# A two-layer adaLN block with a selective scan: four chunks of 256 tokens, LayerNorms with tokens on partitions, another input chain

## What was changed

- The 512-token chunk becomes two chunks of 256, so there are 64 ticks of 256 tokens instead of 48 of mixed sizes. A chunk's sum over states needs one `y` bank, and the two banks take turns. Each piece of 256 tokens now belongs to a chunk of its own.
- A LayerNorm's centring matmul now has the tokens as its stationary side, so its result has tokens on the partitions. ScalarE squares it with an accumulated sum for each token, GpSimd adds epsilon and takes the root, VectorE multiplies by it, and TensorE transposes the result back. The sums of squares on TensorE and the separate copy to `xc` are gone, as is GpSimd's addition in the first LayerNorm behind the scan.
- The convolution's weight rows come as one row, spread over the partitions by TensorE against ones and multiplied with W_in on VectorE instead of GpSimd. The product of W_x and W_dt, the product of W_out with the centring matrix, and the modulation's remaining ten columns are made later in TensorE's order; the next chunk's centring no longer stands between the parts of the first convolution.
- The rows of B of the first four states of the first chunk come from TensorE and ScalarE (`b_first`); the others still go through DRAM, with six buffers instead of four.
- TensorE runs 20 matmuls on ones around the start of the input chain.
- The places of all steps are new (two lines are shown; the rest of the two lists is left out).

```diff
-CHUNKS = [(0, 256), (256, 512), (768, 256)]
+CHUNKS = [(0, 256), (256, 256), (512, 256), (768, 256)]
 NC = len(CHUNKS)
 TMAX = max(n for _, n in CHUNKS)
 
-RESTS = [(0, 0, 256), (1, 256, 256), (1, 512, 256), (2, 768, 256)]
+RESTS = [(0, 0, 256), (1, 256, 256), (2, 512, 256), (3, 768, 256)]
...
-SPREADS = 4
+SPREADS = 6
 PRODS = 4
 PAIRED = [0] * NC
 DBU_AHEAD, DA_AHEAD = 3, 1
+FIRST = 4
+STATES = 512 // CHUNKS[0][1]
+WARM = 6
...
+    ("E", "in_centre", (-4.5, 2.5, 4.667, 27.5)), ("S", "in_square", (-8.5, 1.5, 4.5, 41.75)),
+    ("G", "in_root", (-9.5, 5.333, 5.667, 41.5)), ("V", "in_scale", (-3.5, 8.333, 8.667, 46.667)),
...
+        def y_bank(c, k):
+
+            return y[(k + c) % 2] if TMAX <= 2 * P else y[k]
+
+        def y_of(c, j, d):
 
             at = (j % 2) * DI + d * P
-            return y[j // 2][:, at:at + P]
+            return y_bank(c, j // 2)[:, at:at + P]
...
-                sp.dma_start(x_in[:, n:L], x[:, n:L]).then_inc(ld["x1"], 16)
                 sp.dma_start(W3[:], w3s).then_inc(ld["w3"], 16)
-                for k in range(NS * NC):
+                for k in range(FIRST, NS * NC):
                     c, n, t0, T = tick_of(k)
-                    if n == 0:
+                    if n == (0 if c else FIRST):
...
+                def warm(n):
+
+                    for _ in range(n):
+                        nc.tensor.matmul(da[1][:, 0:P], ones[:], ones[:], start=True, stop=True)
+
+                def prepare_conv():
+
+                    pe.wait_ge(ld["rows"], 16)
+                    for d in range(ND):
+                        nc.tensor.matmul(conv_p[d][:], ones[0:1, :], conv_row[:, d * TAPS * P:(d + 1) * TAPS * P],
+                                         start=True, stop=True).then_inc(s["rows_p"], 1)
...
-                    if c:
+                    if TMAX > 2 * P and c:
                         pe.wait_ge(s["y"], pairs_before(t0))
+                    elif c > 1:
+                        pe.wait_ge(s["y"], pairs_before(CHUNKS[c - 1][0]))
...
-                def variance(name, squares, T):
+                def centred(name, pairs, T):
 
                     o = take(pe, name)
                     for j in range(T // P):
-                        last = nc.tensor.matmul(o[:, j:j + 1], squares[:, j * P:(j + 1) * P], mean, start=True, stop=True)
+                        for k, (x_of, rows) in enumerate(pairs):
+                            last = nc.tensor.matmul(o[:, j * P:(j + 1) * P], x_of[:, j * P:(j + 1) * P], rows,
+                                                    start=(k == 0), stop=(k == len(pairs) - 1))
                     filled(last, name)
...
-                        last = nc.tensor.transpose(o[:, j * P:(j + 1) * P], roots[:, j:j + 1].to_broadcast([P, P]), ident)
+                        last = nc.tensor.transpose(o[:, j * P:(j + 1) * P], tokens[:, j * P:(j + 1) * P], ident)
                     filled(last, name)
...
+                    elif kind == "b_first":
+                        pe.wait_ge(s["bc_f"], 1)
+                        o = take(pe, name)
+                        for k in range(STATES):
+                            row = i * STATES + k
+                            last = nc.tensor.matmul(o[:, k * T:(k + 1) * T], ident[0:NS, row:row + 1].to_broadcast([NS, P]),
+                                                    bc_f[0:NS, t0:t0 + T], start=True, stop=True)
+                        filled(last, name)
...
                     elif st == ("centre", 0):
 
                         pe.wait_ge(sr["yg"], of(r, "yg", ND))
-                        several(name, [(w_outc[:, k, :], own(yg, r)[:, k]) for k in range(ND)]
-                                + [(centre, h_at(t0, T))], T)
-                    elif kind == "var":
-                        pe.wait_ge(sr["r_sq"], of(r, "r_sq", i + 1))
-                        variance(name, own(sq, r), T)
+                        centred(name, [(own(yg, r)[:, k], w_outc[:, k, :]) for k in range(ND)]
+                                + [(h_at(t0, T), centre)], T)
                     elif kind == "spread":
-                        pe.wait_ge(sr["r_rstd"], of(r, "r_rstd", i + 1))
-                        spread(name, rstd[:, tiles], T)
+                        pe.wait_ge(sr["r_xc"], of(r, "r_xc", i + 1))
+                        turned(name, own(xc, r), T)
                     elif st == ("centre", 3):
                         pe.wait_ge(sr["hc"], of(r, "hc", 2))
-                        one(name, b_inc[:], own(hc, r), T)
+                        centred(name, [(own(hc, r), b_inc[:])], T)
                     elif kind == "centre":
                         pe.wait_ge(sr["x_upd"], of(r, "x_upd", {1: 1, 2: 2, 4: 3}[i]))
-                        one(name, centre, own(xr, r), T)
+                        centred(name, [(own(xr, r), centre)], T)
...
+                pe.wait_ge(s["ones"], 1)
+                warm(WARM)
+                prepare_conv()
+                warm(2)
...
-                    if (phase, c, st) == ("before", 0, "in_var"):
-                        prepare_dt(0)
-                    if (phase, c, st) == ("before", 0, "in_spread"):
-                        prepare_dt(1)
-                    if (phase, c, st) == ("before", 0, "bc"):
-                        prepare_out()
+                    if (phase, c, st) in (("before", 0, "in_centre"), ("before", 0, "in_spread")):
+                        warm(WARM)
...
+                def squares(o, spare, sums_of, first, nt, done):
+
+                    for j in range(nt):
+                        ins = nc.scalar.activation(spare[:, j * P:(j + 1) * P], o[:, j * P:(j + 1) * P], ACT.Square,
+                                                   scale=P ** -0.5, accum_out=sums_of[:, first + j:first + j + 1])
+                    ins.then_inc(done, 1)
+
+                def scaled(o, tokens, roots, first, nt, done):
+
+                    for j in range(nt):
+                        ins = nc.scalar.activation(tokens[:, j * P:(j + 1) * P], o[:, j * P:(j + 1) * P], ACT.Identity,
+                                                   scale=roots[:, first + j:first + j + 1])
+                    ins.then_inc(done, 1)
+
                 def before(c, st):
                     t0, T = CHUNKS[c]
                     kind, i = st if isinstance(st, tuple) else (st, 0)
                     if kind == "in_square":
                         o = full(act, (c, "in_centre"))
-                        nc.scalar.activation(cut(in_sq, c), o[:, 0:T], ACT.Square).then_inc(s["in_sq"], 1)
-                        nc.scalar.activation(cut(in_xc, c), o[:, 0:T], ACT.Copy).then_inc(s["in_xc"], 1)
+                        squares(o, cut(in_sq, c), in_var, t0 // P, T // P, s["in_var"])
...
+                    elif kind == "b_first":
+                        o = full(act, (c, st))
+                        a = i * STATES
+                        nc.scalar.activation(b_sb[:, a:a + STATES, 0:T],
+                                             o[:, 0:STATES * T].rearrange("p (k t) -> p k t", k=STATES),
+                                             ACT.Copy).then_inc(s["b_first"], 1)
...
-                    pool.wait_ge(ld["w1"], 16)
-                    for d in range(ND):
-                        rows = w1("conv_row").rearrange("p (k c) -> p k c", k=TAPS)[:, :, d * P:(d + 1) * P]
-                        nc.gpsimd.tensor_tensor(w_conv[:, :, d * P:(d + 1) * P], rows, w1("w_in", P, d * P)[:, None, :]
-                                                .to_broadcast([P, TAPS, P]), ALU.mult).then_inc(s["w_conv"], 1)
...
+                    if k < FIRST:
+                        pool.wait_ge(s["b_first"], k // STATES + 1)
+                    else:
+                        pool.wait_ge(s[f"b_spread{k % SPREADS}"], 16 * ((k - FIRST) // SPREADS + 1))
...
+                        nc.gpsimd.tensor_scalar(var[:, tiles], var[:, tiles], EPS, None, ALU.add).then_inc(sr["r_eps"], 1)
+                        pool.wait_ge(sr["r_eps"], of(r, "r_eps", i + 1))
...
+                def prepare_conv(d):
+
+                    dve.wait_ge(s["rows_p"], d + 1)
+                    dve.wait_ge(ld["w1"], 16)
+                    nc.vector.tensor_tensor(w_conv[:, :, d * P:(d + 1) * P],
+                                            conv_p[d][:].rearrange("p (k c) -> p k c", k=TAPS),
+                                            w1("w_in", P, d * P)[:, None, :].to_broadcast([P, TAPS, P]),
+                                            ALU.mult).then_inc(s["w_conv"], 1)
...
+                def scaled(o, tokens, roots, nt, done):
+
+                    nc.vector.tensor_tensor(tokens.rearrange("p (j f) -> p j f", f=P),
+                                            o[:, 0:nt * P].rearrange("p (j f) -> p j f", f=P),
+                                            roots[:, :, None].to_broadcast([P, nt, P]), ALU.mult).then_inc(done, 1)
...
+                    elif kind == "scale":
+                        o = full(act, (r, ("centre", i)))
```

(140 more changed lines are left out.)

59 lines of the change are left out of this document (31 added, 28 removed), and 153 rows, old and new, of tables (BEFORE, BEHIND).

## The computation

```python
h = _layernorm(x) * (1 + ca) + sa              # sa, ca, ga, ... from silu(c) @ wmod
x = x + ga * _L0_attn_ref(h, ...)              # selective scan over 1,024 tokens
h = _layernorm(x) * (1 + cb) + sb
x = x + gb * _L0_ffn_ref(h, ...)               # 128 -> 512, 512 -> 512 twice, 512 -> 128
h = _layernorm(x) * (1 + ca) + sa              # modulation of layer 1 from here on
x = x + ga * _L1_attn_ref(h, ...)              # W_in, layernorm, gates, recurrence in blocks of 16, W_out
h = _layernorm(x) * (1 + cb) + sb
x = x + gb * _L1_ffn_ref(h, ...)               # 8 experts of rank 64, the top 2 of each token

# _L0_attn_ref
xs, z = split(x @ W_in.T)                      # 256 channels each
u = silu(causal_conv(xs, taps=4) + conv_b)
d_in, Bm, Cm = split(u @ W_x.T)                # 256, 16, 16
delta = softplus(d_in @ W_dt.T + b_dt)
dA = exp(delta * A)                            # 256 channels x 16 states
state = state * dA_t + delta_t * B_t * u_t     # over the tokens
y = sum over states(state * C_t) + u * D
out = (y * silu(z)) @ W_out.T + x
return layernorm(out) * ln_g + ln_b
```

## The kernel as it stood

| | |
|---|---|
| time before, median of 3 runs | 292.58 us (292.53 to 293.31) |
| the profiled execution | 292.81 us, its span on the slowest core 291.0 us |
| spans of the eight cores | 283.8 to 291.0 us |
| TensorE busy | 239.6 us, 82% |
| VectorE busy | 189.1 us, 65% |
| ScalarE busy | 181.0 us, 62% |
| GpSimd busy | 116.7 us, 40% |
| chain that ended last | TensorE 45%, VectorE 14%, GpSimd 13%, DMA 9%, issue 8%, ScalarE 8% |

### One profiled run, no edit

The page is one execution under the profiler, slowest core; times in us unless marked ns, Lnnn a source line. Parts: engine busy times, 40 slices in busy tenths (PEclk is TensorE's granted clock), DMA queues, the critical chain, the costliest instruction groups (busy, mean ns, idle before and its releaser), DMA issues.

```text
span 291.0 us, 3938 instructions; the slowest of 8 cores (283.8 to 291.0 us)
## 1 busy us (share of the span) xinstructions
PE 239.6 (82%) x1160; PEld 185.1 (64%) x1160; DVE 189.1 (65%) x394; ACT 181.0 (62%) x340; POOL 116.7 (40%) x126
## 2 busy tenths in 40 slices
PE   2599668875369878799888879999999999866995
PEld 1497435444258655578657758888887888644664
DVE  1030567589998999749997886868313305388573
ACT  4004745998946886968966696976655453545260
POOL 1401067778999229388463840800010001231100
PEclk9999988997558999799988999999999999988699
DMA  7993155755233101201214200000000000000001
GB/s 157 303 326 128 19 92 67 77 53 138 72 92 98 65 3 61 69 18 52 54 28 43 53 12 19 2 0 2 1 0 0 20 0 0 3 0 0 1 19 37
DMA packets 8900, 15.87 MB, mean 55 GB/s; under 512 B 1152, under 2 KB 6176, under 8 KB 8752
## 3 DMA queue, kind: packets, MB, share of 16 engines
q1 hardware_dynamic: 8592, 15.46, 23.3%
q10 hardware_dynamic: 288, 0.17, 0.2%
HBM read 15.03 MB, written 0.59 MB: 54 GB/s over the span
## 4 chain that ended last, share of the span: by engine, by line
PE 45%; DVE 14%; POOL 13%; DMA 9%; issue 8%; ACT 8%; SPq 1%; POOLq 0%; DVEq 0%; ACTq 0%
PE bank L598 15%; POOL state L925 9%; PE bank L593 7%; PE da L598 5%; DMA b_sb<-b_rows 5%; DVE state L1032 4%; DMA W<-in_w 3%; PE y L565 3%; DVE prod L1045 2%; PE da L593 2%; PE bank L640 2%; ACT da L763 1%; PE bank L527 1%; PE c_all L578 1%; PE c_all L535 1%
## 5 line engine op out<-in xcount | busy, mean ns | idle before, releaser
L925 POOL TENSOR_TENSOR state<-du,b_sb 128x512 f32<-128x512 f32 (+1 forms) x48 | 78.0, 1630 | 17.1 <-DMA b_sb<-b_rows 11.7
L1032 DVE TENSOR_TENSOR_SCAN state<-da,carry,state 128x512 f32<-128x512 f32 (+1 forms) x64 | 62.6, 1005 | 2.9 <-ACT da L763 2.2
L763 ACT ACTIVATE da<-delta,neg_a 128x256 f32<-128x256 f32 (+1 forms) x96 | 51.3, 545 | 19.2 <-DVE state L1032 18.1
L1045 DVE TENSOR_TENSOR prod<-state,c_all 128x512 f32<-128x512 f32 (+1 forms) x48 | 40.6, 846 | 10.3 <-issue 6.6
L950 POOL TENSOR_TENSOR rstd<-var,minus_half 128x2 f32<-128x2 f32 x20 | 14.5, 725 | 76.2 <-DVE var L1114 76.1
L565 PE MATMUL y<-C,prod 128*128 128x128 f32 x256 | 39.4, 291 | 0.0
L598 PE MATMUL bank<-h,W 128*128 128x256 f32 x144 | 35.5, 396 | 1.8 <-ACT h L858 1.2
L565 PEld LDWEIGHTS y<-C,prod 128*128 128x128 f32 x256 | 33.3, 152 | 3.3 <-issue 0.7
L578 PE MATMUL c_all<-bc,sel_c 96*128 96x256 bf16 (+1 forms) x48 | 15.7, 327 | 20.3 <-DVE prod L1045 15.3
L598 PEld LDWEIGHTS bank<-h,W 128*128 128x128 f32 x144 | 27.5, 199 | 6.6 <-ACT h L858 1.4
L1032 DVE TENSOR_TENSOR_SCAN state<-da,state 128x256 f32<-128x256 f32 x32 | 20.4, 676 | 7.0 <-ACT da L763 4.2
(11 more groups left out here) (225 smaller groups left out, 409.5 us busy)
## 6 DMA issues: line engine op xcount, KB each, us to landing
b_sb<-b_rows SPq DMA_DIRECT2D x32, 128.0 KB, 4.6
b_sb<-b_rows SPq DMA_DIRECT2D x16, 256.0 KB, 3.2
W<-in_w SPq DMA_DIRECT2D x1, 3524.0 KB, 22.0
W<-in_w SPq DMA_DIRECT2D x1, 768.0 KB, 7.7
W<-in_w SPq DMA_DIRECT2D x1, 736.0 KB, 9.7
h<-in_wmod SPq DMA_DIRECT2D x1, 640.0 KB, 11.5
out<-x_in SPq DMA_DIRECT2D x4, 128.0 KB, 1.9
x_in<-in_x SPq DMA_DIRECT2D x1, 384.0 KB, 12.4
```

The lines of the kernel that those rows point to most:

```text
L763: nc.scalar.activation(da[d][:, 0:T], delta[:, d, t0:t0 + T], ACT.Exp, scale=neg_a[:, d * NS + n:d * NS + n + 1]).then_inc(s["da"], 1)
L925: nc.gpsimd.tensor_tensor(state[:, k % RING, :, 0:T], du[:, :, t0:t0 + T], b_sb[:, k % SPREADS, None, 0:T].to_broadcast([P, ND, T]), ALU.m ...
L1032: nc.vector.tensor_tensor_scan(tile, da[d][:, 0:T], tile, carry[:, n, d:d + 1] if c else 0.0, ALU.mult, ALU.add).then_inc(s["state"], 1)
L1045: nc.vector.tensor_tensor(prod[:, k % PRODS, :, 0:T], state[:, k % RING, :, 0:T], c_all[:, None, 0:T].to_broadcast([P, ND, T]), ALU.mult). ...
```

## A guess before measuring

Bounds: a latency chain until the state sums run, then the recurrence on VectorE and GpSimd, with TensorE full from about 160 us. 292.6 - 11 + 4 - 7 = 278.6 us; predicted 279 us, range 268 to 289.

## On the chip

New time over old: 0.9716, so faster.

| | before | after |
|---|---|---|
| median | 292.55 us | 283.99 us |
| ratio of after to before | | 0.9716, 95% interval 0.9655 to 0.9776 |
| profiled execution, and its span on the slowest core | 292.81 us, 291.0 us | 284.01 us, 282.2 us |

The account below looks back on a forecast made before the run.

Parts of the forecast that it names:

- The start: Up to the first states: reordered TensorE work about 7 us earlier, first rows of B from TensorE 4 us; together 11 us.
- The middle: The scan: 256-token scans cost VectorE 6.6 us more, of which about 4 us reaches the end as loss.
- The tail: Full TensorE: variance matmuls leave (near 12 us), narrower centring gives back 3 to 4 us; about 7 us saved.
- The slower end that the prediction described: Recurrence limits throughout, ScalarE's and VectorE's extra work queues before scans, last LayerNorms run alone: about 296 us; slower 0.09.

## Afterwards

### Why the prediction was right, and where its terms were off

The prediction gave 279 us in a range of 268 to 289; the measured time is 283.99 us. Direction and range hold, the gain was put at 13.6 us and is 8.3 to 8.6 us. That it came this close is partly luck: the loss in the middle was put 9.2 us too low and the saving behind it 5.0 us too low, and these errors offset each other in part.

**The main cause of the measured outcome.** The net gain is won ahead of the scan's first product, which comes 9.9 us earlier (41.5 us before, 31.6 us after, on the slowest core). From first to last product the kernel is 1.6 us slower, behind it 0.4 us faster. In the mean of the eight cores the start gives 7.4 us, and the 4.1 us lost between first and last product are won back behind it. Two parts of the change were priced alone. With the rows of B of the first four states sent through DRAM again, the kernel is about 5 us slower (ratio to before 0.9892 instead of 0.9716). With the load of the variance matmuls put back on TensorE and nothing else changed, it is about 7.6 us slower (0.9977). Each is what the finished kernel loses without that part, so they are not to be added. No run prices the split or the reordering of the start alone.

**The start: 11 us predicted, 9.9 us measured.** The prediction counted 7 us for moving the modulation's matmuls and other work behind the convolutions and 4 us for making the first rows of B on TensorE. The convolution starts 5.4 us earlier and GpSimd's first state 10.2 us earlier. The split between the two was off: with the first four rows of B sent through DRAM again, the first product comes only 2.0 us later, but the first chunk itself then takes 3.8 us more, since GpSimd waits for three later rows too. Another part was not foreseen: before, the first product comes between 36.9 and 41.5 us on the eight cores, after between 31.6 and 31.9 us, and the slowest core sets the time. Part of that spread is TensorE's clock. The 4.26 us that the prediction read for the modulation columns are those of the slowest core (core 7) at the lower level. The same work on core 0 of the same execution:

```profile
16.21 2.33 PE L527 MATMUL bank<-cond,h 128*128 128x1 f32 x20
18.41 1.11 PE L640 MATMUL bank<-h,w_conv 128*128 128x256 f32 x4
```

Cores 3, 6 and 7 take 4.26 us, the other five 2.3 to 2.4 us, and these three are also the last with their first product (39.9 to 41.5 us against 36.9 to 39.4).

**The middle: 4 us lost predicted, 13.2 us measured by the end of token 767. This term was mis-sized.** The prediction had 6.6 us of extra scan time on VectorE in view and thought that part of it would be covered. The scans do take 87.6 us in sum instead of 83.1 and the products 42.8 instead of 40.6. But the scans also wait 15.0 us for ScalarE's decays instead of 6.4, and ScalarE makes the decays in halves (59.0 us instead of 51.3) among squares taken block by block. The prediction named these decays as "somewhat more" and gave them no size. The first scans and the decays before:

```profile
L1032 DVE TENSOR_TENSOR_SCAN state<-da,state 128x256 f32<-128x256 f32 x32 | 20.4, 676 | 7.0 <-ACT da L763 4.2 <-POOL state L925 2.7
...
L763 ACT ACTIVATE da<-delta,neg_a 128x256 f32<-128x256 f32 x64 | 29.6, 475 | 14.1 <-DVE state L1032 13.2
...
L763 ACT ACTIVATE da<-delta,neg_a 128x512 f32<-128x512 f32 x32 | 21.7, 687 | 5.1 <-DVE state L1032 4.9
```

Up to the end of token 767 alone, VectorE is busy 9.2 us more (100.7 us instead of 91.5) and idle 4.0 us more, which makes the 13.2 us; its waits for decays there grow from 5.6 to 13.1 us, others shrink. This is read from the traces; no run isolates it from the order.

**The tail: 7 us saved predicted, 12.0 us measured from token 768 on, and mostly not for the reason given.** The prediction took 80 variance instructions off TensorE for 12 us and gave 3 to 4 us back for the narrower centring. There are 96 of them, for 14.2 us, and the centring hardly changes (21.9 us before, 22.5 us after), so centring, variances and spreading fall by 13.6 us, from 46.5 to 32.9 us. That saving does not come back as time one for one. With the variance load put back on TensorE the last chunk stays at 45.6 us (45.0 without it), and 3.7 to 4 us show up behind the last product, cores of like clock compared. What shortens the last chunk from 56.6 to 45.0 us is rather work that VectorE no longer has there: it is busy for 34.0 us instead of 46.1, and its instructions other than scans and products fall from 58 (16.2 us) to 9 (4.3 us). Of such work 7.0 us more stand behind the last product, where VectorE has room, and 3.0 us more ahead of token 768, where they make the middle longer. That the new order does this is read from the traces; no run undoes it alone.

**What the prediction treated as additive was not.** The new LayerNorm alone, on the old chunks and order, took 308.4 us: its centred result holds one of three PSUM banks until VectorE has scaled it, and TensorE waited 12.2 us for that between 148 and 220 us. The new kernel with the old 256, 512, 256 chunks took 310.0 us: there the 512-token convolution held TensorE for 8.80 us and the whole early start was lost by the end of the first chunk. The slower end that the prediction described, decays and scaling queueing in front of the scans, is not what happened in these two: the scaling itself came late in VectorE's order, and TensorE waited for it. Of the described way the new kernel has the 15.0 us for which its scans wait for decays.

### What to carry to other kernels

- Cut both profiles at the same events of the computation and compare stretch by stretch, on all cores and not the slowest alone. An early start, a slower middle and a quicker last chunk were told apart only so; busy sums rose on all engines while the time fell.
- An intermediate that stays in PSUM until a second engine has read it trades engine work for bank time: look at who frees the bank and when, before counting matmuls saved. To price an engine's relief, put its load back into the finished kernel rather than undo the change, as the order of work belongs to the change: the undone LayerNorm gave 337.56 us, the load alone 291.36 us.
- An earlier start is kept only if the next chunk's inputs become ready earlier too.

### What the runs showed of the hardware

TensorE's pace at the start does not follow the recorded granted clock. Before, the profile records 1.00 from 0 to 40 us, yet the four first convolution instructions take 2.05 us (0.51 us each) on core 7, 1.11 us on core 0 of the same execution, and 3.62 us for 16 (0.23 us each) after. In the new kernel 12 instructions on ones take 2.91 us at 10.13 us and 1.50 us at 13.24 us. These are the two levels of the clock, 1.2 and 2.4 GHz. Ahead of the slow convolution TensorE was busy for 3.06 us of the first 10 and 8.13 us of the next 10; ahead of the fast one for 9.02 of the first 10 us and without a gap from there. The Trainium skill ("TensorE: Matmul & The Clock Gate", "What's actually happening") says that an idle array runs at 1.2 GHz and goes to 2.4 GHz after it has been busy. The durations agree with it; the recorded clock of 1.00 does not. Yet spending matmuls on it brought no earlier first state here: without the 20 matmuls on ones it comes at 27.2 us in the mean of the cores, with them at 27.4 us.

Later the recorded clock and the times do agree. Behind the last product of the new kernel the same work takes 86.3 to 86.5 us on the five cores with 13.7 us at a granted clock of 0.50, and 81.7 us on the three with 3.4 us.

Summing squares per token on ScalarE costs a second instruction: 0.27 us for 128 columns and 0.20 us to read the accumulator. On GpSimd the two-column addition takes 0.22 us and the power 0.73 us.
